# A transformer block: attention and the sorted experts put into one unrolled stage

**Profiler page.** How to read it: one execution, slowest core, us unless ns; L and a number is a source line. 1 busy time by engine, 2 the same in 40 slices (tenths; PEclk the granted TensorE clock), 3 DMA queues, 4 the chain that set the end, 5 groups by cost and what they waited for, 6 DMA issues and landing times. The chain is left out here.

```text
span 3724.1 us, 58265 instructions
## 1 busy us (share of the span) xinstructions
PE 3443.1 (92%) x20083; PEld 2069.3 (56%) x20083; DVE 1391.2 (37%) x3265; ACT 1750.4 (47%) x2521; POOL 254.9 (7%) x316
## 2 busy tenths in 40 slices
PE   4999999999999999999999999487979889888997
PEld 2555555555555555555555555266855445457886
DVE  4222122222222122122121222525467768676565
ACT  3444444444444444444444444325526556554433
POOL 0000000000000000000000000060011111112211
PEclk9999999999999999999999999588969999999998
DMA  6100000100000100000100000394344344332212
GB/s 243 63 18 18 12 18 18 35 18 18 12 18 18 35 18 18 18 18 12 40 18 12 18 18 20 117 329 159 104 95 69 53 64 70 64 96 88 68 56 79
DMA packets 138539, 211.02 MB, mean 57 GB/s; under 512 B 12688, under 2 KB 102704, under 8 KB 137264
## 3 DMA queue, kind: packets, MB, share of 16 engines
q1 hardware_dynamic: 129968, 182.12, 17.9%
q0 software_dynamic: 8320, 25.17, 2.0%
HBM read 129.38 MB, written 77.59 MB: 56 GB/s over the span
## 5 line engine op out<-in xcount | busy, mean ns | idle before, releaser
L479 ACT ACTIVATE probs<-f_ps 128x1024 f32<-128x1024 f32 x1027 | 981.8, 1024 | 1097.3 <-PE f_ps L371 1097.3
L383 PE MATMUL acc<-probs,nat 128*64 128x512 f32 x4096 | 963.6, 602 | 0.0
L383 PEld LDWEIGHTS acc<-probs,nat 128*64 128x64 f32 x4096 | 259.8, 136 | 501.7 <-issue 420.0
L371 PE MATMUL f_ps<-uv_high 64*128 64x512 f32 x2054 | 446.1, 431 | 2.2 <-issue 1.2
L924 ACT ACTIVATE att_probs<-att_st 128x1024 f32<-128x1024 f32 (+3 forms) x388 | 297.4, 812 | 278.9 <-PE att_st L853 278.6
L371 PE MATMUL f_ps<-uv_low,uv_high 64*128 64x512 f32 x2054 | 404.8, 390 | 0.0
L371 PE MATMUL f_ps<-uv_high,uv_low 64*128 64x512 f32 x2054 | 401.2, 387 | 0.0
L836 PE MATMUL att_s<-att_k_stack,att_q_stack 96*128 96x512 f32 x836 | 299.6, 408 | 54.4 <-issue 31.6
L530 DVE TENSOR_TENSOR total<-misc,total 128x512 f32<-128x512 f32 x132 | 91.3, 692 | 548.1 <-PE misc L395 548.1
L959 DVE CUSTOM_DVE_ANT_0 att_unused<-att_s,att_mask 128x128 bf16<-128x128 f32 (+3 forms) x554 | 254.6, 484 | 92.0 <-PE att_s L836 88.0
L510 DVE TENSOR_SCALAR proj<-misc 128x512 f32<-128x512 f32 x132 | 91.3, 692 | 495.5 <-PE misc L412 495.5
(11 more groups left out here) (222 smaller groups left out, 4366.1 us busy)
## 6 DMA issues: line engine op xcount, KB each, us to landing
w<-packed_factors SPq DMA_DIRECT2D x68, 512.0 KB, 3.8
sorted_rows<-zeros SPq DMA_DIRECT2D x72, 128.0 KB, 2.0
moe_rows<-sorted_rows SPq DMA_DIRECT2D x72, 128.0 KB, 2.0
sorted_out<-moe_res SPq DMA_DIRECT2D x72, 128.0 KB, 1.7
att_k_stack<-qk_high SPq DMA_DIRECT2D x36, 256.0 KB, 7.2
att_q_stack<-qk_high SPq DMA_DIRECT2D x72, 128.0 KB, 6.1
att_v_win<-v_aug SPq DMA_DIRECT2D x18, 512.0 KB, 9.9
packed_factors<-factor_records SPq DMA_DIRECT2D x8, 1024.0 KB, 9.8
```

The source lines that it names most:

```text
L371: last = nc.tensor.matmul(f_ps[:, RUN_OF[s][1], h, :], mine[part, kind, rows], other[part, 1 - kind, cols], start=(n == 0), stop=(n == 2))
L383: last = nc.tensor.matmul(acc[h * R:(h + 1) * R, :], nat[par][:, kind, blk, h * R:(h + 1) * R], probs[:, n % 2, i, h, :], start=(blk == 0) ...
L479: nc.scalar.activation(probs[:, n % 2, i, :, :], f_ps[:, i, :, :], ACT.Sigmoid).then_inc(probs_ready, 1)
```

**Timings so far.**

| what | value |
|---|---|
| median of 3 runs | 3729.55 us |
| lowest and highest | 3724.39 and 3730.03 us |
| the profiled execution, its own time | 3725.57 us |
| its span in the profile | 3724.1 us |
| mean granted TensorE clock | 0.962 |
| PE busy | 3443.1 us, 92% |
| DVE busy | 1391.2 us, 37% |
| ACT busy | 1750.4 us, 47% |
| POOL busy | 254.9 us, 7% |
| first and last start of a transpose of expert rows | 2537.7 and 2718.8 us |

**Reference program.**

```python
y = layernorm(x1)
q, k, v = heads(y @ wq), heads(y @ wk), heads(y @ wv)      # 16 heads of 16
attn = softmax(where(causal, q @ k.T / 4, lowest))
h = y + rmsnorm(merge(attn @ v) @ wo, attn_norm_w)
dense = h + rmsnorm(silu(h @ w1) * (h @ w3) @ w2, ff_norm_w)
probs = softmax(y @ router_w)                              # 8 experts
topw, topi = top_k(probs, 2)
g = silu(y @ ew1[e]) * (y @ ew3[e]);  eo = g @ ew2[e]      # for each expert e
out = x1 + dense + rmsnorm(sum(topw * eo[topi]), moe_norm_w)
```

**Patch.** Attention and the experts become one stage, `stage_attention_experts`, written out without loops. Each score matmul now contracts one head's 48 rows (49 with the maximum) that lie in one half of the partitions, and two successive matmuls use the two halves. From turn 4 on, every two steps of attention also take one block of sorted rows, its work placed among that of the steps on each engine. The PSUM tile `st` has two banks in place of four, and the experts have one bank for transposes and one for products, where they had eight. Silu is made from tanh on ScalarE and two operations on VectorE. The scatter of token rows runs on GpSimd in the first 32 steps. The expert weights are split on GpSimd during the first layer and kept in DRAM, from which the new stage loads them. The attention result goes to DRAM and is loaded by the output stage.

```diff
-            def s_unit(slot, u, turn):
-
-                qb, c, h = UNITS[u]
-                n = CHUNK if qb // 4 > c else max(2, qb % 4 + 1) * P
-                bank = (u + 1) % 3
-
-                if u >= 3:
-                    pe.wait_ge(max_done, turn * (NU + 1) + u - 2)
-                elif u == 2 and not (isinstance(turn, int) and turn == 0):
-                    pe.wait_ge(max_done, turn * (NU + 1))
-                nc.tensor.matmul(s_ps[:, bank, 0:n], q_stack[slot][0:96, h, qb * P:(qb + 1) * P],
-                                 k_stack[slot][0:96, h // 2, c * CHUNK:c * CHUNK + n],
-                                 start=True, stop=True).then_inc(s_ready, 1)
...
+class ExpertWeights:
...
+def stage_attention_experts(nc, qk_high, qk_low, v_aug, o_parts, routing, experts, cleared, y_rows, ident, batches, seq):
...
+    FIRST = TURNS - 2 * B // NG
...
+        st = ctx.enter_context(nc.psum_tensor("att_st", [P, 2, CHUNK], F32))
+        s_ps = ctx.enter_context(nc.psum_tensor("att_s", [P, 3, CHUNK], F32))
+        o_ps = ctx.enter_context(nc.psum_tensor("att_o", [P, CHUNK], F32))
+        turned = ctx.enter_context(nc.psum_tensor("moe_turned", [P, CHUNK], F32))
+        prod = ctx.enter_context(nc.psum_tensor("moe_prod", [P, CHUNK], F32))
...
+        def period(turn, g):
+
+            return (turn - FIRST) * (NG // 2) + g // 2
...
+            def s_unit(turn, u):
+                qb, c, h = UNITS[u]
+                if u >= 3:
+                    pe.wait_ge(max_done, maxima_before(turn) + u - 2)
+                elif u == 2 and turn >= 1:
+                    pe.wait_ge(max_done, maxima_before(turn))
+                n = CHUNK if qb // 4 > c else max(2, qb % 4 + 1) * P
+                part = slice(HALF * (h % 2), HALF * (h % 2) + TERMS)
+                nc.tensor.matmul(s_ps[:, (u + 1) % 3, 0:n], q_stack[turn % SLOTS][part, h // 2, qb * P:(qb + 1) * P],
+                                 k_stack[turn % SLOTS][part, h // 2, c * CHUNK:c * CHUNK + n],
+                                 start=True, stop=True).then_inc(s_ready, 1)
...
+            def st_unit(turn, g, pr):
+                kb, c = GROUPS[g]
+                before = exps_before(turn, g) + pr
+                if before >= 1:
+                    pe.wait_ge(exp_ready, before)
+                lo = min(kb % 4, 2) * P if kb // 4 == c else 0
+                for sub in range(2):
+                    part = slice(HALF * sub, HALF * sub + TERMS + 1)
+                    last = nc.tensor.matmul(st[:, sub, lo:CHUNK], k_stack[turn % SLOTS][part, pr, kb * P:(kb + 1) * P],
+                                            q_stack[turn % SLOTS][part, pr, c * CHUNK + lo:(c + 1) * CHUNK],
+                                            start=True, stop=True)
+                last.then_inc(st_ready, 1)
...
+            for turn in range(TURNS):
+                pe.wait_ge(v_in[turn % SLOTS], 16 * (turn // SLOTS) + 16)
+                for g in range(NG):
+                    for_turn, us = units(turn, g)
+                    first = g == NG - EARLY
+                    todo = [u for u in us if for_turn < TURNS]
+                    n_turn, n_g = ahead(turn, g)
+                    n = period(turn, g)
+                    if first and todo:
+                        pe.wait_ge(qk_in[for_turn % SLOTS], 192 * (for_turn // SLOTS) + 192)
+                    if n_g == 0 and n_turn < TURNS:
+                        pe.wait_ge(top_in[n_turn % SLOTS], 32 * (n_turn // SLOTS) + 32)
+
+                    if todo and not first:
+                        s_unit(for_turn, todo[0])
+                    if n_turn < TURNS:
+                        st_unit(n_turn, n_g, 0)
+                    if todo and not first:
+                        s_unit(for_turn, todo[1])
+                    pv(turn, g)
+                    if g % 2 == 0 and -1 <= n < B - 1:
+                        turn_rows(n + 1)
+                    if g % 2 == 1 and n >= 1:
+                        turn_gate(n - 1)
+                    if n_turn < TURNS:
+                        st_unit(n_turn, n_g, 1)
+                    if first and turn + 1 < TURNS:
+                        top_unit(turn + 1)
+                    if todo and first:
+                        s_unit(for_turn, todo[0])
+                        s_unit(for_turn, todo[1])
+                    if todo:
+                        s_unit(for_turn, todo[2])
+                        s_unit(for_turn, todo[3])
+                    if g % 2 == 0 and n >= 0:
+                        if n == 0:
+                            pe.wait_ge(w_in, 16 * 2 * E)
+                            expert_of(0)
+                        up_rows(n)
+                        if n + 1 < B:
+                            expert_of(n + 1)
+                    if g % 2 == 1 and n >= 2:
+                        down_rows(n - 2)
...
+                    if g % 2 == 0 and n >= 3:
+                        res_part(n - 3)
+                    if g % 2 == 1 and n >= 0:
+                        tanh_part(n)
+                    if n_turn < TURNS:
+                        exp(n_turn, n_g, 0)
+                    if GROUPS[g][0] == 4 * GROUPS[g][1] + 3:
+                        keep(GROUPS[g][1], turn)
+                    if g % 2 == 0 and -1 <= n < B - 1:
+                        z_part(n + 1)
+                    if g % 2 == 1 and n >= 1:
+                        g_part(n - 1)
+                    if n_turn < TURNS:
+                        exp(n_turn, n_g, 1)
...
+            def gate_part(b):
+                dve.wait_ge(tanh_done, b + 1)
+                nc.vector.scalar_tensor_tensor(half[:, :], half[:, :], 1.0, prod[:, 0:D], ALU.add,
+                                               ALU.mult).then_inc(half_done, 1)
+                dve.wait_ge(half_done, b + 1)
+                if b >= 2:
+                    dve.wait_ge(gate_turned, b - 1)
+                nc.vector.scalar_tensor_tensor(gate[:, b % 2, :], prod[:, D:], 0.5, half[:, :], ALU.mult,
+                                               ALU.mult).then_inc(gate_done, 1)
...
+                    if todo:
+                        maximum(for_turn, todo[0])
+                    if g % 2 == 1 and n >= 0:
+                        gate_part(n)
+                    if todo:
+                        maximum(for_turn, todo[1])
+                        maximum(for_turn, todo[2])
+                    if g % 2 == 0 and -1 <= n < B - 1:
+                        z_part(n + 1)
+                    if g % 2 == 1 and n >= 1:
+                        g_part(n - 1)
+                    if todo:
+                        maximum(for_turn, todo[3])
...
+                    t = turn * NG + g
+                    if t < T:
+                        pool.wait_ge(staged_in[t % 2], 16 * (t // 2) + 16)
+                        for r in range(RANKS):
+                            nc.gpsimd.indirect_dma_start(routing.sorted_rows,
+                                                         bass.IndirectOffsetOnAxis(routing.place[:, r, t:t + 1], 0),
+                                                         staged[:, t % 2, :], None).then_inc(scattered[t % 2], 16)
...
+                nc.gpsimd.tensor_copy(e_high[:, at, :], e_raw[:, at, :]).then_inc(e_rounded, 1)
+                pool.wait_ge(e_rounded, n + 1)
+                nc.gpsimd.tensor_tensor(e_low[:, at, :], e_raw[:, at, :], e_high[:, at, :].bitcast(F32),
+                                        ALU.subtract).then_inc(e_split, 1)
...
-            stage_experts(nc, expert_raw, expert_in, sources, routing, (scattered, 16 * RANKS * (ntok // P)), qkv_stores, ident,
-                          waited, ntok)
...
+            stage_qkv(nc, held, yh, yl, qkv_raw, qkv_in, [], qk_high, qk_low, v_aug, ident, ntok)
+        stage_attention_experts(nc, qk_high, qk_low, v_aug, o_parts, routing, experts, (cleared, 16 * routing.blocks), y_rows,
+                                ident, batches, seq)
...
-            o_raw = ctx.enter_context(nc.sbuf_tensor("o_raw", [P, batches * (HEADS // 4), seq], F32))
-            stage_attention(nc, qk_high, qk_low, v_aug, o_raw, ident, waited, batches, seq)
...
+        stage_attention_out(nc, o_parts, y_rows, wo, attn_w, hh, hl, h_rows, fw, ident, batches, seq)
```

More of the change, by code:

```diff
@@ L299, in stage_pairs @@
         split_done = sem("split_done")
+        e_in, e_out = [sem(f"e_in{i}") for i in range(2)], [sem(f"e_out{i}") for i in range(2)]
+        e_rounded, e_split = sem("e_rounded"), sem("e_split")
         block = ctx.enter_context(nc.Block())
@@ new lines, in stage_attention_experts @@
+def stage_attention_experts(nc, qk_high, qk_low, v_aug, o_parts, routing, experts, cleared, y_rows, ident, batches, seq):
+    HQ = HEADS // 4
+    TURNS = batches * HQ
+    SLOTS = 3
+    NB = seq // P
+    GROUPS = [(kb, c) for c in range(2) for kb in range(4 * c + 4)]
+    DIAG = [g for g, (kb, c) in enumerate(GROUPS) if kb // 4 == c]
```

(187 more changed lines are left out.)

652 lines of the change are left out of this document (211 added, 441 removed).

**Forecast.** TensorE was taken to bound both merged stages: 144 x 3.4 + 48 x 2.6 = 615 us against 723, 108 us less; with some twenty from the projections and a few given back, 125 us less. Predicted 3605 us, range 3515 to 3690.

**Outcome.** The edit cost 6.4% of the run time.

The changed kernel takes 3965.2 us (median of 4 runs, 3961.2 to 3970.2) against 3729.8 us before: a ratio of 1.0641, 95% interval 1.0628 to 1.0654, or 235 us more. It was forecast to take 125 us less.

What follows compares the result with a forecast made beforehand.

Steps and rivals of the forecast that it cites:

- the round trip of the attention result: Output stage: loading the attention result, together with draining the last blocks, was to give back a few us of the gain.
- a step without experts: Merged stage, attention alone: exponentials alternating with score matmuls on an undoubled tile keep it at about 2.6 us, 48 times.
- The step of 3.4 us: Merged stage, attention with half a block: 2.56 + 1.25 us on TensorE less 0.4 us for row halves, 144 times.
- 0.4 us back: Merged stage: two matmuls on different halves overlap in part, saving a seventh of eight score matmuls' 8 x 0.353 us.
- some twenty us: Projections: losing the scatter and the weight loads that ran beside them may save some twenty us more.
- the loop's returns: Attention before: three returns of the loop add 31.6 us, which the change takes away.
- the wait for scattered rows: Before the change: TensorE waits 18.3 us for the scattered rows, which the change takes away.
- VectorE, feared as nearly as tight: Merged stage: four more operations a block raise VectorE from 2.4 to 3.2 us a step, nearly as tight as TensorE.
- The strongest way to the other side: Merged stage: halves do not overlap, engines wait for one another; 4.4 us a step, 759 us, kernel about 3745 us.

**Why the prediction was wrong.**

The forecast was a gain of 125 us; the merged kernel took 235 us more than the one before (3965 against 3730 us).

**The main cause** is a burst of loads ahead of a small one, which the forecast had no term for. At the start of each turn SyncE issues 13 loads, 2 MB, for the turn after next, and the next block's sorted rows behind them. The rows then land up to 12.8 us after issue (2.3 us in the median), and TensorE, in order, stands still for them: 88 us in 10 waits, and in one followed closely the granted clock fell from 1.00 to 0.50. With the loads issued two a step and the rows first, that wait was gone, and the kernel took 3847.5 us: 118 of the 235 us. Whether the spreading or the order did it was not tried apart.

**The second term** is the round trip of the attention result through DRAM. The forecast gave it "a few" us. The output stage had two buffers and asked for the next chunk only when TensorE was about to need it, and it took 135 us where it had taken 80 us. Four buffers alone gave back 49 us (3916.5 us).

**The third** is TensorE's clock under half-row matmuls, the score matmuls that contract the 48 rows of one half of the partitions. The forecast took durations from a stretch at the full clock and gave 2.6 us to a step without experts; such a step took 4.7 us, and the granted clock was 0.50, the 1.2 GHz level, all through these turns. With score matmuls over the rows of both halves (full rows), all else alike, the clock rose to 1.00 in most of these turns and the kernel took 3923.3 us, 42 us less; with the other two costs gone full rows were worth 33 us. So half rows are the part of the change that costs the clock. They did so in part without the rest of the change too: in the kernel before, which has two score tiles, half rows ran at 1.00 for most of the stage, and the one run took 3710.6 us, 19 us less than with that kernel's own 96 rows, yet once the clock fell there for some 50 us with no wait of TensorE above 0.7 us ahead of it. With the scatter left out the clock of the merged stage still stayed at 0.50. Why it stays down there without a break, and not in the kernel before, is open; that half-row matmuls must also wait, on one score tile, for the exponential of the pair before is a guess that no run tested alone.

**The step of 3.4 us** for attention with half a block was the fourth miss. It rested on 0.4 us back from matmuls on two halves that overlap. They do overlap: in the kernel before they brought a step from 2.56 to 2.31 us, 0.25 us. Beside the experts next to nothing of it was left. With the loads spread, half rows took 4.0 us a step, falls of the clock included; with full rows as well it was 3.87 us, at a clock of 1.00 and TensorE 97% busy. That is about 2.56 + 1.25 us, the sum of the two stages apart. By the starts of the transposes, blocks under half rows that ran at a clock of 1.00 throughout were shorter than the same blocks under full rows by about 0.05 us a step on average. In the Trainium skill, the page "TensorE: Matmul & The Clock Gate", section "Part 3: Packing small matmuls — row/col tiling", says that matmuls on different row groups run at once; the trace of the changed kernel agrees, with two score matmuls that start 0.01 us apart (start us, length):

```profile
2987.55 0.50 PE L1161 MATMUL att_s<-att_k_stack,att_q_stack 48*128 48x512 f32 x1
2987.56 0.38 PE L1178 MATMUL att_st<-att_q_stack,att_k_stack 49*128 49x256 f32 x1
```

The step's length was not set by that. With the first three costs gone, the kernel's 3765.7 us is 161 us above the forecast of 3605 us; 0.47 us in each of 144 steps is 68 us of it, and the 46 steps without experts, 197 us where 2.6 us a step make 120 us, another 77 us.

**A term that came true and was lost again:** some twenty us were forecast to go from the projections. They did, 19 us from first to last matmul, but TensorE then waited 33.5 us for the loads of the merged stage's first turn, and that stage began within 2 us of where the experts had begun.

**What was right:** the loop's returns and the wait for scattered rows went away, 50 us by the trace, and TensorE bounds the merged stage where blocks are taken. VectorE, feared as nearly as tight, made TensorE wait for 23 us in all. The strongest way to the other side was named, 4.4 us a step and 3745 us, but with a wrong reason: the halves do overlap, and the largest loss was a queue of loads, not engines in step with one another. The chance of 0.10 given to "slower" and the upper bound of 3690 us were too sure for a change that moved four kinds of work at once.

**What stays open.** With the three costs taken away the kernel took 3765.7 us, still 38 us above before. The 46 steps without experts took 197 us there; at 2.56 us they would take 118 us. The scatter on GpSimd and the single score tile both lie in that stretch. Leaving the scatter out was worth 7 us with half rows, at the lower clock; with full rows it was not tried. After the scatter, full rows took 3.3 us a step, with 7.6 us of 60 waited for the exponentials. At that pace 34 of the 79 us are lost in every step alike, and the single tile has a part in them; the other 45 us are lost while the scatter runs, and their cause is not settled.

**What to carry to other kernels.**

When two stages that are each bound by TensorE are merged, the time to expect is the sum of their steps; a gain must come from gaps between and within the stages, and each gap can be read from the trace before (here 50 us). List, for every load that the merged stage needs soon, what is issued on the same engine ahead of it: a burst that was harmless in a stage of its own delays the small load of the other. And take durations at the full clock only for a stage in which the matmuls are issued as densely and fill as many rows as in the trace they come from.

**What the runs showed of the hardware.**

The granted clock did not go with TensorE's busy time. In the turns without experts of the changed kernel it was 0.50 for 226 us, with TensorE busy for 185.55 us of them, and for 9.41 of 10 us in one stretch without a long wait. With the rows of both halves, in the same place, it was 1.00 with TensorE busy for 8.42 of 10 us. With half rows and two score tiles, in the kernel before, it was 1.00 as well (38.14 of 40 us busy), and then fell to 0.51 for the next 40 us with TensorE busy for 39.43 of them and no wait above 0.7 us ahead of the fall. Where blocks are taken and the loads are spread, it fell for a few us in every turn with half rows (0.87 in 40 us with 38.15 us busy), and with full rows not once in 563 us, 544.24 us busy. What in half-row matmuls does this, the idle rows or the overlap, the runs do not tell.
